# Time mix: the reciprocal of the denominators as exp(-ln) on ScalarE with one Newton step on VectorE

### Which function is being tuned?

```python
def step(carry, kv):
    a, b, p = carry
    kt, vt = kv
    uk = kt + time_first
    q = jnp.maximum(uk, p)
    e1 = jnp.exp(p - q)
    e2 = jnp.exp(uk - q)
    num = e1 * a + e2 * vt
    den = e1 * b + e2
    den_safe = jnp.where(den == 0.0, 1.0, den)
    wkv = jnp.where(den == 0.0, 0.0, num / den_safe)
    ...
out = x + jnp.einsum('bth,hd->btd', r * wkv, Wo)   # r = sigmoid(rx @ Wr)
...
x = _layernorm(x + time_mix(x))
x = _layernorm(x + mixture_of_experts(x))
x = _layernorm(x + attention(x))
x = _layernorm(x + network_with_fwht(x))
```

### What was edited?

The tile `c2` held the denominator less one; it was doubled (2 den) on ScalarE and inverted on VectorE. Now ScalarE makes c1 = exp(-ln(c2 + 1)), a seed for 1/den, and VectorE makes near = (c2 + 1) c1 and rec = (near - 2) c1, the negative of the Newton step; y = -0.5 rec f, where f is the numerator times (gate + 1). The gate's tanh is issued ahead of the wait for "fb", the gated product ahead of the Newton step, and GpSimd's split of the next group waits for "fb" instead of "num".

```diff
--- before.py
+++ after.py
@@ -217,11 +217,11 @@
         pmax, bsum = (sb(n, [P, 1 + WHOLE]) for n in ("pmax", "bsum"))
         asum = pmax
         f_vec = Steps(sem("front_vector"), ["stats", "mv", "rstd", "shift"])
-        b_vec = Steps(sem("back_vector"), ["p", "d", "t", "c2v", "b", "a", "fb", "fa", "num", "rec", "gated", "y"])
+        b_vec = Steps(sem("back_vector"), ["p", "d", "t", "c2v", "b", "a", "fb", "fa", "num", "gated", "near", "rec", "y"])
         e_vec = Steps(sem("end_vector"), ["res", "stats", "mv", "rstd", "shift"])
         f_sca = Steps(sem("front_scalar"), ["std", "xhat", "xn", "hi"])
         s_sca = Steps(sem("start_scalar"), ["gate"])
-        b_sca = Steps(sem("back_scalar"), ["over2", "c2", "over1", "c1", "f", "den", "hi_y"])
+        b_sca = Steps(sem("back_scalar"), ["over2", "c2", "over1", "c1", "f", "log", "seed", "hi_y"])
         e_sca = Steps(sem("end_scalar"), ["std", "out"])
         f_pen = Steps(sem("front_tensor"), ["xT", "k", "v", "r"])
         b_pen = Steps(sem("back_tensor"), ["wo"])
@@ -311,7 +311,7 @@
                     split_y(i - 1)
                 for n in range(5):
                     weights(i, n)
-                wait(pool, b_vec, i, "num")
+                wait(pool, b_vec, i, "fb")
                 if front:
                     split(i + 1)
                 for n in range(5, PARTS):
@@ -457,10 +457,11 @@
                     front_normalise(i + 1)
                     turned(i + 1)
                     split(i + 1)
+                gates(i)
                 wait(act, b_vec, i, "fb")
-
-                nc.scalar.activation(c2[:, :], c2[:, :], ACT.Copy, scale=2.0, bias=2.0).then_inc(b_sca.sem, 1)
-                gates(i)
+                nc.scalar.activation(c1[:, :], c2[:, :], ACT.Ln, bias=1.0).then_inc(b_sca.sem, 1)
+                wait(act, b_sca, i, "log")
+                nc.scalar.activation(c1[:, :], c1[:, :], ACT.Exp, scale=-1.0).then_inc(b_sca.sem, 1)
                 if end:
                     end_normalise(i - 1)
                 wait(act, b_vec, i, "y")
@@ -559,14 +560,19 @@
                 nc.vector.tensor_tensor(f[:, :], f[:, :], v_ps, ALU.add).then_inc(b_vec.sem, 1)
 
             def result(i):
-                wait(dve, b_sca, i, "den")
-                nc.vector.reciprocal(c2[:, :], c2[:, :]).then_inc(b_vec.sem, 1)
                 wait(dve, s_sca, i, "gate")
                 wait(dve, b_vec, i, "num")
                 nc.vector.scalar_tensor_tensor(out=f[:, :], in0=gate[:, :], scalar=1.0, in1=f[:, :],
                                                op0=ALU.add, op1=ALU.mult).then_inc(b_vec.sem, 1)
-                wait(dve, b_vec, i, "gated")
-                nc.vector.tensor_tensor(y[:, :], f[:, :], c2[:, :], ALU.mult).then_inc(b_vec.sem, 1)
+                wait(dve, b_sca, i, "seed")
+                nc.vector.scalar_tensor_tensor(out=c2[:, :], in0=c2[:, :], scalar=1.0, in1=c1[:, :],
+                                               op0=ALU.add, op1=ALU.mult).then_inc(b_vec.sem, 1)
+                wait(dve, b_vec, i, "near")
+                nc.vector.scalar_tensor_tensor(out=c2[:, :], in0=c2[:, :], scalar=-2.0, in1=c1[:, :],
+                                               op0=ALU.add, op1=ALU.mult).then_inc(b_vec.sem, 1)
+                wait(dve, b_vec, i, "rec")
+                nc.vector.scalar_tensor_tensor(out=y[:, :], in0=c2[:, :], scalar=-0.5, in1=f[:, :],
+                                               op0=ALU.mult, op1=ALU.mult).then_inc(b_vec.sem, 1)
 
             def body(i, front=True, end=True):
                 distance(i)
```

### What does the profiler show before the change?

How to read it: one execution, slowest core, us unless ns; L and a number is a source line. 1 busy time by engine, 2 the same in 40 slices (tenths; PEclk the granted TensorE clock), 3 DMA queues, 4 the chain that set the end, 5 groups by cost and what they waited for, 6 DMA issues and landing times. The chain is left out here.

```text
span 1783.8 us, 36815 instructions
## 1 busy us (share of the span) xinstructions
PE 1425.9 (80%) x10449; PEld 927.5 (52%) x10451; DVE 1112.1 (62%) x2613; ACT 775.9 (43%) x1562; POOL 847.5 (48%) x742
## 2 busy tenths in 40 slices
PE   3667572449999888998989168888899896999997
PEld 1333231427777666666666145555565563566564
DVE  3888985575565455565656367767666665454554
ACT  2656652324444344444444235454544442343443
POOL 2455462425556366666766327757567664000000
PEclk9878786569999999999999589989899997999999
DMA  6344543003223366666666510010000000000000
GB/s 209 125 134 143 166 127 126 1 17 111 104 104 110 114 115 122 115 122 117 119 113 119 150 55 1 2 48 1 2 1 2 1 1 1 1 24 12 12 24 24
DMA packets 94782, 129.19 MB, mean 72 GB/s; under 512 B 10480, under 2 KB 78320, under 8 KB 94320
## 3 DMA queue, kind: packets, MB, share of 16 engines
q1 hardware_dynamic: 67824, 90.29, 16.4%
q0 software_dynamic: 26880, 37.83, 12.0%
HBM read 55.23 MB, written 72.85 MB: 72 GB/s over the span
## 5 line engine op out<-in xcount | busy, mean ns | idle before, releaser
L1647 POOL TENSOR_TENSOR moe_lo<-moe_lo,moe_hi 128x512 f32<-128x512 f32 x192 | 249.2, 1314 | 170.8 <-ACT moe_lo L1842 169.2
L1323 POOL DMA_INDIRECT acc<-ex_y,ex_token x144 | 223.9, 1555 | 132.3 <-DVE ex_y L1403 72.3
L1842 ACT ACTIVATE moe_lo<-ps 128x512 f32<-128x512 f32 x192 | 114.5, 597 | 163.4 <-PE ps L1758 161.2
L1893 DVE TENSOR_REDUCE at_top<-ps 128x2 f32<-128x512 f32 (+1 forms) x204 | 130.5, 680 | 68.4 <-PE ps L1712 66.3
L1000 POOL DMA_INDIRECT slots<-sh_rows,sh_slot x128 | 124.3, 971 | 96.4 <-DVE sh_slot L1126 64.9
L1348 ACT ACTIVATE ex_sil<-ps 128x176 f32<-128x176 f32 x146 | 46.4, 318 | 211.1 <-PE ps L115 207.2
L1753 PE MATMUL ps<-at_q,moe_hi 128*128 128x512 f16 x384 | 117.7, 389 | 18.1 <-ACT moe_lo L1842 9.1
L113 PE MATMUL ps<-tm_xhi,l_hi 128*128 128x512 f16 x192 | 79.3, 413 | 65.9 <-POOL tm_xlo L299 65.9
L2084 POOL COPY ff_xc<-x 128x1024 f32 x9 | 10.3, 1140 | 219.1 <-PE ps L2097 209.9
L1390 DVE SCALAR_TENSOR_TENSOR ex_hid<-ex_sil,ex_weight,ps 128x176 f32<-128x176 f32 x146 | 58.0, 397 | 89.7 <-ACT ex_sil L1348 89.6
L113 PE MATMUL ps<-ff_xhi,l_hi 128*128 128x512 f16 x256 | 97.9, 382 | 2.4 <-DVE ff_xlo L2178 2.4
(11 more groups left out here) (301 smaller groups left out, 4426.8 us busy)
## 6 DMA issues: line engine op xcount, KB each, us to landing
ex_rows<-slots SPq DMA_DIRECT2D x150, 144.5 KB
slots<-x SPq DMA_DIRECT2D x72, 289.0 KB, 4.2
tm_wraw<-in_moe SPq DMA_DIRECT2D x64, 186.0 KB, 2.4
moe_lo<-acc SPq DMA_DIRECT2D x8, 1024.0 KB, 6.8
acc<-x SPq DMA_DIRECT2D x34, 128.0 KB, 3.6
x<-in_x SPq DMA_DIRECT2D x4, 1024.0 KB, 11.1
acc<-x SPq DMA_DIRECT2D x8, 512.0 KB, 4.9
out<-x SPq DMA_DIRECT2D x8, 512.0 KB, 2.9
```

What stands on the lines that cost most here:

```text
L1323: nc.gpsimd.indirect_dma_start(k.d_acc[s % ACCS], bass.IndirectOffsetOnAxis(token[:, s:s + 1], 0), y[:, s % YRING, :], None, compute_op=AL ...
L1647: nc.gpsimd.tensor_tensor(pr[:, v % RING_P, :], ex[:, v % RING_E, :], bias[:, g, t - kt, :, :].rearrange("p r n -> p (r n)"), ALU.mult)\
L1842: nc.scalar.activation(ex[:, v % RING_E, :], ps[:, 3 + v % 2, :], ACT.Exp, scale=SCALE)\
L1893: nc.vector.tensor_reduce(top[:, t, g, r0:r0 + heads], ps[:, 1 + u % 2, :].rearrange("p (r n) -> p r n", r=heads), AX_X, ALU.max).then_inc ...
```

### How fast was the old version?

| | |
|---|---|
| time before, median of 3 | 1783.67 us (1783.25 to 1784.38) |
| the profiled execution's own time | 1785.59 us |
| its span in the profile | 1783.8 us |
| PE busy | 1425.9 us (80%) |
| DVE busy | 1112.1 us (62%) |
| ACT busy | 775.9 us (43%) |
| POOL busy | 847.5 us (48%) |
| reciprocal of the time mix, L563 | 8 of 6.55 us, the first at 61.0 us and the last at 279.6 us |

### What was predicted before the run?

The prediction took TensorE's k alone to set each group's scan in the time mix. Seven boundaries give 11 us and the last group 4 us, 15 us together, for a forecast of 1769 us, range 1762 to 1778.

### Did it help?

New time over old: 0.9974, so close to no change.

| | before | after |
|---|---|---|
| median | 1784.87 us (1781.96 to 1790.03, 20 runs) | 1780.3 us (1776.41 to 1784.03, 20 runs) |
| ratio after to before | | 0.9974, interval 0.9967 to 0.9981 |
| span of the profiled execution | 1783.8 us | 1780.2 us |
| DVE busy | 1112.1 us | 1088.5 us |
| start of the stage behind the time mix | 302.84 us | 296.00 us |

What follows compares the result with a forecast made beforehand.

Steps and rivals of the forecast that it cites:

- seven group boundaries: Time mix, from each group to the next: k ready about 1.6 us earlier at each, 11 us together.
- 4 us behind the last group: Last group of the time mix, where no k is wanted: the chain to the output projection shortens by 4 us.
- k sets the boundary: At each group's opening scan on VectorE: after the change TensorE's k alone decides when the scan starts.
- k would be ready 1.6 us earlier: Next group's k on TensorE: GpSimd's split starts 2.3 us earlier, 0.7 us of that is lost.
- the 0.7 us that the forecast had allowed for: GpSimd's split in the time mix: estimated loss from meeting VectorE products from SBUF, out of 2.3 us.
- VectorE would gain 2.4 to 3.7 us a group: Time mix without the reciprocal: y ends near 192.8 to 194.1 instead of 196.47, for VectorE alone.
- the later end of the forecast: ScalarE's seed in the time mix: ready at 190.5 with one more table load, instead of 189.2.
- Later stages only shift: Stages behind the time mix: they should only shift, with no gain or loss of their own.
- The rival: Early split held behind VectorE's products until y: k some 6 us later at seven boundaries, about 1822 us; slower had chance 0.06.

### Why was the prediction wrong?

Forecast were 1769 us, 15 us less: 11 us from seven group boundaries at 1.6 us each, with the next group's k as what sets them, and 4 us behind the last group. The direction was right. The size was not: 4.6 us were measured.

The main cause: the next group's k set the boundary, as forecast, but its matmuls ran longer at TensorE's lower clock, 8.02 us instead of 7.12 in the mean of the seven boundaries, so that these gained 4.67 us together instead of 11. What the change did gain is what one line of it gains alone, the earlier start of GpSimd's split of the next input. Put alone into the old kernel, the line gave a ratio of 0.9971 (0.9957 to 0.9985) to it, the whole change 0.9974 (0.9967 to 0.9981). The rest of the change, with the split's wait put back to where it had been, was slower than the old kernel, 1.0032 (1.0018 to 1.0045). VectorE worked 23.6 us less over the whole run, but in the time mix it waited 16.1 us more, for k, for the seed and for the output projection.

- **k sets the boundary: right. k would be ready 1.6 us earlier: wrong.** In the changed kernel the scan waited for k at six of the seven boundaries. In the one that the forecast was read from, the split started 2.4 us earlier relative to the denominator's product; 2.3 had been said. It then took 2.85 us instead of 2.13, the 0.7 us that the forecast had allowed for. What it had not allowed for is the matmuls of k themselves: from k's first matmul to the end of its last it was 6.7 us before and 8.2 us after. TensorE had stood idle for 6.94 us ahead of k, and the granted clock was 0.50 (1.2 GHz) until 189.5 us, 5.7 us behind k's first matmul; in the old kernel it was 0.50 until 192.8 us, 2.8 us behind it. So 13 of the 24 matmuls ran at 0.43 us each instead of 6, one in between in either kernel, the rest at 0.22 us. The Trainium skill, TensorE: Matmul & The Clock Gate, section "Wait — 56ns, not 53.3ns?", gives 426.7 ns at 1.2 GHz and 215.7 ns at 2.4 GHz from start to start at 512 columns; the trace agrees. 2.40 less 0.72 less 1.44 leaves 0.24 us of the forecast 1.6 at this boundary; over the seven it was 4.67 us (the last scan started 218.75 us behind the first before, 214.08 after) instead of 11. The 0.90 us by which k took longer in the mean are 6.3 us over the seven.
- **What the lower clock cost the changed kernel.** How much of k falls into it differs from boundary to boundary, also within a kernel: with the earlier split alone in the old kernel k took 8.31 us at one boundary and 6.68 at the next, with TensorE idle for 7.20 and 6.93 us ahead of it. With 28 matmuls of no use put into the idle time of the changed kernel the clock stood at 1.00 while k was projected, k took 5.36 us, the scan waited for it at no boundary, and the ratio fell from 0.9974 to 0.9917 (0.9897 to 0.9937).
- **VectorE would gain 2.4 to 3.7 us a group: wrong.** From the denominator's product to y it was 11.36 us, forecast were 7.7 to 9.0, and it is 10.57 (180.54 to 191.11). The seed came 6.05 us after that product instead of at most 5.4: the gate ended 1.3 us behind the product instead of 0.7. Both the logarithm and the exponential have a table load of 1.28 us ahead of them, which the later end of the forecast had counted. The Trainium skill, ScalarE: Activation LUTs, section "Table sets: the hidden batching unit", counts one load for a logarithm and an exponential after it, since one set holds both; in this kernel the trace shows a load ahead of each, and the trace decides. And the three products behind the seed were priced at 1.16 us each; with GpSimd splitting weights at the same time they took 1.22, 1.80 and 1.40 us (the product that makes y had taken 1.39 in the old kernel too).
- **The table loads did not take the gain.** With a plain copy for the logarithm (the result is then not the time mix's) VectorE's wait for the seed over the whole time mix fell from 12.4 to 0.3 us, and its wait for k rose from 22.2 to 31.1; the time mix ended only 3.45 us earlier. With extra matmuls ahead of k, and the granted clock at 1.00 while it was projected, the same copy made the time mix end 7.0 us earlier.
- **The last group: 4 us forecast, 2.2 us measured.** The 4 us were more than the forecast's own 2.4 to 3.7 us for VectorE in a group. From the last scan to the next stage it was 44.67 us and is 42.49. Of the scan-to-y part 3.2 us went (30.31 to 27.08 us); 1.05 us came back behind y, because GpSimd, slowed in its weights, started the split of y 2.1 us after y instead of 1.2.
- **Later stages only shift: not in this pair.** They took 3.25 us longer in the profiled execution after. But over all eight kernels profiled, the same work took between 1480.6 and 1487.1 us: 1480.6 with the early split alone, 1480.95 in the kernel before, 1487.1 with the split put back. Neither the size nor the order follows the stage's end. Whether the roughly 2 us between the stage's 6.84 and the medians' 4.6 are such scatter was not tried and stays open.

The rival (a split held until y is out, 6 us later at each boundary) did not happen: the split, begun beside the numerator's first product, took 0.7 us longer, and no more.

### What carries over to other kernels?

A long instruction that ends at the same time as another engine's work is worth only the distance to that other work: find what would set the boundary without it, and change that first; here one changed wait gave the whole gain. Price work on the second engine at the clock it will have, not at that of the old schedule: here k began earlier after TensorE's idle time, and in the mean of seven boundaries its matmuls took 0.9 us longer. And a replacement with more instructions and two SBUF operands must be priced beside what the neighbouring engine does at that moment.

### What did the runs show of the hardware that was not expected?

- The 6.55 us reciprocal of VectorE left GpSimd undisturbed: beside it the split took 2.12 to 2.13 us, and weight casts 0.49 us. VectorE's products of two tiles in SBUF and GpSimd hold each other up: casts of 1.20 to 1.48 us beside such products, the split 2.85 us beside the numerator's first product (2.86 where the reciprocal had been left in) and 2.97 us beside the gate's, and the gate's product 1.78 us instead of 1.16 when it came while the split was under way. The Trainium skill, SBUF — State Buffer, section "SBUF: two separate sides", says that a VectorE instruction with two SBUF inputs and a GpSimd instruction that reads SBUF exclude one another for the whole instruction, whoever starts first; the trace agrees in both directions.
- Matmuls of no use made the kernel faster. 28 a group in TensorE's idle time cost nothing that the scan could see and brought the granted clock to 1.00 for the k behind them; the ratio of the changed kernel to the old one fell from 0.9974 to 0.9917.
